# Eight places for gathered rows, and the row work in three pipelines over chunks, in a graph network kernel

## The chip, the cores and the metric

The kernel is one program on one core of a Trainium2 chip. The metric is the device time of one execution in microseconds (us). PE is the matrix engine (TensorE), DVE the vector engine (VectorE), ACT the scalar engine (ScalarE), POOL is GpSimd, SP the engine that issues plain DMAs (SyncE). In the rows PEld is PE's weight load, and SPq the issue of a DMA by SP.

## What is computed

N = 6250 rows of 128 features, and 206,250 edges (100,000 random pairs in both directions and a loop on each row), sorted by destination. Two networks follow each other, both with a residual; g(.) is a layer norm without gain, then relu. Cut to what matters:

```python
h = relu(layernorm(x)); x = x + L0(h)      # L0: two rounds with edge features
h = relu(layernorm(x)); x = x + L1(h)      # L1: mean of the neighbours

# L0
ef  = relu(concat(h[row], h[col]) @ ei_w1 + ei_b1) @ ei_w2 + ei_b2      # 64 per edge
ew  = sigmoid(ef @ ew_w + ew_b)
out1 = layernorm(gelu(gcn(h, W1, b1, ew))) * g1 + b1n
ef  = layernorm(ef + relu(concat(out1[row], out1[col], ef) @ eu_w1 + eu_b1) @ eu_w2 + eu_b2)
ew  = sigmoid(ef @ ew_w + ew_b)
out2 = layernorm(gelu(gcn(out1, W2, b2, ew))) * g2 + b2n
# gcn: deg = segment_sum(ew, col) + 1; sum over edges of dinv[row] * ew * dinv[col] * (x @ W)[row], own row too

# L1
c = segment_sum(h[src], dst) / max(count, 1)
b = concat(h, c) @ W + bias
out = relu(b / max(norm(b), 1e-12))
```

## The kernel before

Rows lie in SBUF as 128 partitions of NT = 49 rows each, row p*49+t on partition p (127 partitions are full, the last holds 27), so that a whole matrix is a tile of 128 x 6272 values. Edges are handled in G = 404 groups of 512 (GE), U = 4 groups a step, STEPS = 101 steps. The stages run one after another, each a block in which every engine has its own program, joined by semaphores, and a barrier behind it.

1. **Setup**: loads, layer norm of x by chunks of TB = 4 tiles, tables `tab_p`, `tab_q` and others written to memory.
2. **edge_round(False)**, the first edge stage. For each step POOL issues 16 indirect gathers of 128 rows (L715), four for each group u, into `rows_gat`, which has U = 4 places. SP stores the gathered rows to `kept_d` for later (`keep_rows`, wait L699, store L700), and loads for each group the row of relative destinations (L745, into `rel_row`) and a window of 32 table rows (L748, into `win`), after the group's place is free (`used`, a PE or DVE counter). ACT or DVE makes a one-hot matrix of the window (L992, L996 by ACT in the first stage, L774 by DVE in the second). PE multiplies it with the window and adds the gathered rows. DVE and ACT go on with the edge's small network down to the weight of the edge. PE adds up degrees (L939), two steps behind.
3. **gcn**: `degrees`, `transpose_project` of the scaled rows into the accumulator `acc`, **sum_kept_round** (the rows kept in `kept_d` come back by SP's DMAs, L1101 and L1107, and are summed per destination by PE, DVE and POOL), `project_acc` (49 times: DVE copies a tile out of `acc`, L1613; PE multiplies it, L1599; ACT copies it to `h_sb`, L1630), then scale, bias and gelu over the whole matrix (L1698, L1699, L1704).
4. `layernorm` (L1437 to L1460, each instruction over all 6272 values), `transpose_project` with u1 and with u2 (L1491 to L1553, chunks of 4 tiles), each followed by `store_tables` (L1644).
5. **edge_round(True)**, the second edge stage: wider rows (192 + 128 values) and three more PE products for each tile of edges (L906, L914, L924, L925).
6. gcn again, with x loaded anew inside `project_acc` (L1586, L1588), `layernorm` twice (L1458 adds to x), `split_rows` (x to memory, L1280; three bf16 parts of h; codes for the count).
7. **count_round** (L1313 to L1426), the neighbours' mean of L1, PE at work throughout.
8. `project_acc` with x fetched from memory (L1576), scale, own part, norm and residual over the whole matrix (L1732 to L1747), output by one DMA of 127 partitions and one of a single partition (L1757, L1759).

In the edge stages the order between engines is this. POOL may gather step it once ACT has copied the step's indices to `idx` (`next_indices`, in the middle of ACT's step it-1, and behind PE's step it-2), and group u once its place is used up by step it-1 and its rows are stored:

```python
pool.wait_ge(s_idx, it + 1)
for u in range(U):
    pool.wait_ge(free, done(it * U + u - U))
    if not first:
        pool.wait_ge(s_keep[u], 16 * it)
```

SP's step it runs over u: wait for the four gathers of (it-1, u), store them, wait until (it-1, u) is used, load relative row and window of (it, u). Everything that SP issues goes through one queue, in order.

Of the kernel before, what the change touches and what calls it, by code (L numbers as in the profile page):

```python
# [16 lines left out]
def build(nc, x, src, dst, W1, b1, W2, b2, ln1_g, ln1_b, ln2_g, ln2_b, ei_w1, ei_b1, ei_w2, ei_b2,  # L17
# [46 lines left out]
    with ctx:  # L64
# [25 lines left out]
        rows_gat = counts_sb[:, 0:U * SUB * (PR + D)].rearrange("p (u j f) -> p u j f", u=U, j=SUB)  # L90
        assert U * SUB * (PR + D) <= NT * D and WE <= P
# [39 lines left out]
        rel_rows = pieces[:, o5:o5 + U * GE].rearrange("p (u e) -> p u e", u=U)  # L131
        o5 += U * GE
        rel_row = rel_rows[ED:WE, :, :]
# [15 lines left out]
        hot = pieces[:, o5:o5 + U * SUB * WIN].rearrange("p (u j w) -> p u j w", u=U, j=SUB)  # L149
        o5 += U * SUB * WIN  # L150
        win = sb("win", [P, U, PR])
# [10 lines left out]
        te = pieces[:, o5:o5 + 2 * SUB * ED].rearrange("p (s j f) -> p s j f", s=2, j=SUB)  # L162
        o5 += 2 * SUB * ED
        uT = pieces[:, o5:o5 + 2 * GE].rearrange("p (s e) -> p s e", s=2)
        o5 += 2 * GE
        assert o5 <= o_idx and o6 <= o_idx
# [22 lines left out]
        u1 = sb("u1", [P, D])  # L189
        u2 = sb("u2", [P, D])  # L190
# [39 lines left out]
        s_gat = [[sem(f"rows_in{u}_{j}") for j in range(SUB)] for u in range(U)]  # L230
        s_win = [sem(f"window_in{u}") for u in range(U)]
# [11 lines left out]
        s_keep = [sem(f"rows_kept{u}") for u in range(U)]  # L243
# [35 lines left out]
        all_sems = [s_load, s_store, s_pool, s_dve, s_act, s_pe, s_idx, *sum(s_gat, []), *s_win, s_hotT, s_hot, s_t,  # L279
                    s_relu, s_u, s_urelu, s_z, s_zcp, s_sum, s_acc, s_stage, s_sig, s_sqrt, s_kept,  # L280
                    *s_keep, s_sq, s_oh, s_look, s_pick, s_w, s_hit, s_built, s_count, s_prod, s_staged, s_fold, s_pads, s_dsts, s_srcs, *s_x,
                    s_weights, s_consts, s_bias, s_rel, s_relq, s_srcq, s_span, s_stats, s_var, s_scaled, s_norm, s_turn,
                    s_turned, s_proj, s_tab, s_col, s_cols]
# [66 lines left out]
        with nc.Block() as block:  # L350
# [60 lines left out]
            def _(act):  # L411
# [53 lines left out]
                load(u1[:, :], eu_w1[0:D, :])  # L465
                load(u2[:, :], eu_w1[D:2 * D, :])
# [59 lines left out]
            def _(dve):  # L526
# [118 lines left out]
                for u in range(U):  # L645
                    nc.vector.tensor_copy(win[0:ED, u, ED:PR], pd[1][0:ED, 0:D])
# [50 lines left out]
        def keep_rows(sp, it, u, keep):  # L697
            for j in range(SUB):
                sp.wait_ge(s_gat[u][j], 16 * (it + 1))  # L699
            sp.dma_start(kept_d[ds(it * U + u, 1), :, :].rearrange("o p (j d) -> (o p) j d", d=D),  # L700
                         rows_gat[:, u, :, keep:keep + D]).then_inc(s_keep[u], 16)
# [741 lines left out]
        def layernorm(v, scratch, gain=None, shift=None, relu_to=None, before=None, add_to=None):  # L1443
            with nc.Block() as block:
                @block.vector
                def _(dve):
                    link = chain(dve, s_dve)
                    for op in before or ():
                        link(op())
# [334 lines left out]
```

## Time and profile before

| | us |
|---|---|
| median of 3 runs (9374.41 to 9407.74) | 9377.26 |
| profiled execution, its own time | 9398.28 |
| its span, first to last instruction | 9396.5 |
| PE busy in the span | 6004.7 (64%) |
| DVE busy | 4054.0 (43%) |
| POOL busy | 3468.3 (37%) |
| ACT busy | 2877.3 (31%) |
| moved by DMA | 1008.85 MB, mean 107 GB/s |

The span is what the profile's rows are set against. The execution's own time is 1.8 us longer, and lies 21 us above the median of the runs. Busy time does not count register work, semaphore waits or the issue of plain DMAs. Since the stages follow each other, shares over the whole span say little; each stage has to be read by itself.

### The profile page before, as it was taken

The page shows a single profiled execution, that of the slowest core. Times are in us where ns is not written, and L with a number is a line of the kernel's source. Part 1 is how long each engine was busy: PE and PEld are TensorE (multiplying, and loading weights), DVE is VectorE, ACT ScalarE, POOL GpSimd, SP SyncE. Part 2 cuts the span into 40 slices and gives each one's busy share as a digit, 9 for nine tenths or more (in the row PEclk, how much of TensorE's full clock was granted, in tenths as well). Part 3 has the DMA queues.
Part 4 walks back from the last instruction along what each step waited for, and adds up shares of the span by engine and source line. Part 5 has one row for each costly group of instructions (what it writes and reads, how often), then busy time and mean ns, then how long its engine had stood idle before and what let it go on. Part 6 is the DMA issues. An engine that isn't in the chain of part 4 may idle for free. (4 is left out here: it accounts for less than half of the span.)

```text
span 9396.5 us, 195924 instructions
## 1 busy us (share of the span) xinstructions
PE 6004.7 (64%) x47627; PEld 4515.6 (48%) x47627; DVE 4054.0 (43%) x19475; ACT 2877.3 (31%) x5542; POOL 3468.3 (37%) x4865
## 2 busy tenths in 40 slices
PE   1333333333333885788888888888886786099992
PEld 1333333333333774455555555555554675088871
DVE  2233332333324887222222222222223885788863
ACT  1222222222222553222222222222222554166651
POOL 0555555555553110344444444444443111012220
PEclk7555555555555666566666666666767676599995
DMA  2433333434333772444444444444443774000000
GB/s 62 120 108 109 108 109 107 109 109 109 109 109 100 221 219 89 120 120 120 119 118 122 115 122 122 122 121 121 125 119 90 213 224 137 22 1 0 0 0 27
DMA packets 897329, 1008.85 MB, mean 107 GB/s; under 512 B 157684, under 2 KB 688729, under 8 KB 896446
## 3 DMA queue, kind: packets, MB, share of 16 engines
q1 hardware_dynamic: 738832, 583.22, 20.9%
q0 software_dynamic: 155136, 423.83, 16.7%
q10 hardware_dynamic: 3296, 1.04, 0.1%
q8 instruction: 27, 0.44, 0.0%
q14 instruction: 38, 0.31, 0.0%
HBM read 767.92 MB, written 239.70 MB: 107 GB/s over the span
## 5 line engine op out<-in xcount | busy, mean ns | idle before, releaser
L715 POOL DMA_INDIRECT counts<-tab_pr,idx x1616 | 1539.2, 952 | 2036.5 <-issue 965.9
L715 POOL DMA_INDIRECT counts<-tab_p,idx x1616 | 1533.6, 949 | 1405.6 <-DMA kept_d<-counts 678.1
L953 PE MATMUL pz<-win,pieces 32*128 32x64 f32 x3232 | 775.8, 411 | 1094.6 <-issue 931.8
L953 PEld LDWEIGHTS pz<-win,pieces 32*128 32x128 f32 x3232 | 723.9, 321 | 1142.4 <-issue 1136.1
L785 DVE BATCH_NORM_STATS2 st<-pz 128x6 f32<-128x64 f32 x1616 | 252.7, 219 | 2142.4 <-remote 1224.4
L924 PE MATMUL pz<-wz,pieces 96*128 96x65 f32 x3232 | 767.6, 327 | 261.7 <-ACT pieces L1022 261.7
L992 ACT ACTIVATE pieces<-pieces,iota_col 32x512 f32<-32x512 f32 x404 | 289.0, 715 | 2071.6 <-DMA win<-tab_q 1627.1
L1022 ACT ACTIVATE pieces<-pu,eub 128x512 f32<-128x512 f32 x404 | 277.5, 687 | 1929.4 <-PE pu L914 833.1
L939 PE MATMUL pd<-pieces,wts 128*2 128x32 f32 x6464 | 377.8, 238 | 716.1 <-DVE acc L845 476.1
L914 PE MATMUL pu<-pieces,win 96*128 96x512 f32 x808 | 640.7, 886 | 228.3 <-issue 206.3
L924 PEld LDWEIGHTS pz<-wz,pieces 96*128 96x128 f32 x3232 | 644.9, 247 | 294.5 <-ACT pieces L1022 294.2
L925 PE MATMUL pz<-wv,pieces 128*128 128x65 f32 x3232 | 784.0, 332 | 0.0
L939 PEld LDWEIGHTS pd<-pieces,wts 128*2 128x2 f32 x6464 | 335.6, 107 | 892.3 <-DVE acc L845 613.3
L831 DVE TENSOR_SCALAR pieces<-iota_row,rel 128x32 f32<-128x32 f32 x3232 | 574.0, 246 | 257.3 <-issue 252.2
L1350 PE MATMUL pz<-counts,pieces 128*128 128x286 bf16 x4557 | 682.5, 284 | 0.1
L925 PEld LDWEIGHTS pz<-wv,pieces 128*128 128x128 f32 x3232 | 648.6, 248 | 0.0
L1264 POOL TENSOR_TENSOR acc<-acc,pieces 128x32 f32 x808 | 198.5, 246 | 1180.1 <-issue 1076.6
L901 PE MATMUL pt<-pieces,win 32*64 32x512 f32 x808 | 590.0, 818 | 0.0
L1414 POOL TENSOR_TENSOR acc<-acc,staged_sums 128x11 f32 x806 | 188.1, 233 | 1067.1 <-issue 954.2
L1325 DVE TENSOR_SCALAR pieces<-cell_ids,tmpb 128x540 bf16<-128x540 f16 x1612 | 571.7, 355 | 0.0
L791 DVE TENSOR_TENSOR pieces<-counts,pz 128x256 f32<-128x256 f32 x404 | 169.5, 420 | 837.9 <-remote 565.9
L1350 PEld LDWEIGHTS pz<-counts,pieces 128*128 128x128 bf16 x4557 | 442.0, 97 | 101.5 <-ACT counts L1377 0.4
(281 smaller groups left out, 10005.0 us busy)
## 6 DMA issues: line engine op xcount, KB each, us to landing
kept_d<-counts SPq DMA_DIRECT2D x808, 256.0 KB
counts<-kept_d SPq DMA_DIRECT2D x808, 256.0 KB
pieces<-rel_d SPq DMA_DIRECT2D x808, 64.0 KB
counts<-srcp_d SPq DMA_DIRECT2D x808, 64.0 KB
counts<-tab_p,idx POOLq DMA_INDIRECT x1616
counts<-tab_pr,idx POOLq DMA_INDIRECT x1616
win<-tab_qs SPq DMA_DIRECT2D x404, 24.0 KB
win<-tab_q SPq DMA_DIRECT2D x404, 8.0 KB
```

Of the source, the lines that this page charges most:

```text
L715: pool.indirect_dma_start(out=rows_gat[:, u, j, 0:width], out_offset=None, in_=table, in_offset=bass.IndirectOffsetOnAxis(ap=idx[:, par, u ...
L831: last = nc.vector.tensor_scalar(hot[:, u, j, :], iota_row[:, :], rel[:, ds(i * SUB + j, 1)], None, ALU.is_equal)
L901: nc.tensor.matmul(pt[u % 2][0:ED, :], win[ED:WE, u, 0:ED], tT[ED:WE, u, :], start=False, stop=True, skip_group_check=True).then_inc(s_t, 1)
L914: nc.tensor.matmul(pu[u % 2][:, :], win[0:WE, u, ED:PR], tT[0:WE, u, :], start=False, stop=True, skip_group_check=True).then_inc(s_u, 1)
L924: nc.tensor.matmul(o, tT[0:WE, u, j * P:(j + 1) * P], wz[0:WE, :], start=True, stop=False)
L925: last = nc.tensor.matmul(o, uT[:, u % 2, j * P:(j + 1) * P], wv[:, :], start=False, stop=True)
L939: last = nc.tensor.matmul(pd[u % 2][0:2, u // 2 * WIN:(u // 2 + 1) * WIN], wts[:, u, j, :], hot[:, u, j, :], start=(j == 0), stop=(j == SU ...
L953: last = nc.tensor.matmul(pz[u % 2][:, j * ED:(j + 1) * ED], tT[ED:WE, u, j * P:(j + 1) * P], win[ED:WE, u, 0:ED], start=True, stop=True)
L992: nc.scalar.activation(apart, rel_row[:, u, :], ACT.Square, bias=iota_col[ED:WE, 0:1], scale=-1.0).then_inc(s_sq, 1)
L1022: nc.scalar.activation(uT[:, u % 2, :], pu[u % 2][:, :], ACT.Relu, bias=eub1[:, 0:1]).then_inc(s_urelu, 1)
L1325: last = nc.vector.tensor_scalar(hit_c[:, g % 2, j, :], cell_ids[:, :], code[:, ds(i * 2 + j, 1)], None, ALU.is_equal)
L1350: last = nc.tensor.matmul(pz[par][:, 0:CN], h3[:, k, t, :], counts[:, par, t, :], start=(t == 0 and k == 0), stop=(t == NT - 1 and k == 2))
```

## The change

**Edge stages.** The gathered rows, relative rows and windows get 2 x U = 8 places: a parity of the step is added to each (`rows_first`, `rows_again`, `rel_rows`, `win`; `win` moves into `tmpb`, the one-hot and `te` tiles to the end of `pieces`). The four semaphores of a group's gathers become one that counts to 64. POOL waits for the use and the store of step it-2. ACT copies the indices of step it+1 at the start of its step it, after the gathers of step it-1 have landed. SP loads relative rows and windows of step it+1 in its step it. The loops have two steps in a body. The part of the windows that is the same for all (`wu`) is kept apart and copied eight times at the start of the second edge stage.

**Row work.** `project_acc`, `layernorm`, `store_tables`, `split_rows` and the blocks between them go. In their place stand `finish_first`, `finish_second` and `finish_last`, each one block in which 13 chunks of four tiles pass from engine to engine: POOL copies four tiles out of `acc` (`fetch_acc`), PE multiplies them, DVE scales each tile (one instruction a tile, from PSUM), ACT does the gelu, DVE the statistics (`bn_stats`, one a tile), ACT the normalizing (one a tile), DVE gain and shift, PE the transposes and the products (u1 and u2 side by side, 256 wide, as `u12`). The variances are made in two halves of the chunks. Tables, x and the output are stored in four pieces as they come ready. In `finish_second` POOL also adds a row to x, takes the rests of the bf16 split and makes the codes. The reload of x moves into the second `sum_kept_round`, on SP behind the first load.

```diff
-        def keep_rows(sp, it, u, keep):
-            for j in range(SUB):
-                sp.wait_ge(s_gat[u][j], 16 * (it + 1))
+        def keep_rows(sp, rows, it, par, k, u, keep):
+            sp.wait_ge(s_gat[par][u], 16 * SUB * (k + 1))
...
-            def step(it, par, first):
+            def step(it, par, k, first):
                 pool.wait_ge(s_idx, it + 1)
                 pool.nop(nofuse=True)
                 for u in range(U):
-                    pool.wait_ge(free, done(it * U + u - U))
-                    pool.nop(nofuse=True)
                     if not first:
-                        pool.wait_ge(s_keep[u], 16 * it)
+                        pool.wait_ge(free, done((it - 2) * U + u))
+                        pool.nop(nofuse=True)
+                        pool.wait_ge(s_keep[par][u], 16 * k)
                         pool.nop(nofuse=True)
...
+                    def step(it, par, k):
+                        firsts = bases_of(SP, it + 1)
+                        for u in range(U):
+                            keep_rows(sp, rows, it - 1, 1 - par, k - 1 + par, u, width)
+                            sp.wait_ge(used, done((it - 1) * U + u))
+                            windows_of(it + 1, 1 - par, k + par, u, firsts)
...
-                    def next_indices(it, par):
-                        act.wait_ge(s_z, done((it - 1) * U - 1))
+                    def next_indices(it, par, k):
+                        for u in range(U):
+                            act.wait_ge(s_gat[par][u], 16 * SUB * k)
+                        act.nop(nofuse=True)
...
                     load(0, 0)
+                    if x_again:
+                        sp.wait_ge(s_pads, 1)
+                        sp.dma_start(x_sb[0:FULL, :, :],
+                                     x[0:FULL * NT, :].rearrange("(p t) d -> p t d", t=NT)).then_inc(s_x[0], 16)
+                        sp.dma_start(x_sb[FULL:FULL + 1, 0:REST, :],
+                                     x[FULL * NT:N, :].rearrange("(p t) d -> p t d", p=1)).then_inc(s_x[0], 16)
                     two_by_two(sp, step)
+                    if x_again:
+                        sp.wait_ge(s_x[0], 32)
...
+        def scale_aggregates(dve, c, bias):
+            a, n = CHUNKS[c]
+            dve.wait_ge(s_aggr, c + 1)
+            for k in range(n):
+                last = nc.vector.scalar_tensor_tensor(h_sb[:, a + k, :], pt[c % 2][:, k * P:(k + 1) * P],
+                                                      dinv[:, a + k:a + k + 1], rowv[:, bias, :], ALU.mult, ALU.add)
+            last.then_inc(s_aggs, 1)
...
+        def finish_first():
...
+                    for c in range(NC):
+                        multiply_acc(pe, c, staged_, w1[:, :])
+                        if c >= 8:
+                            turn_rows(pe, c - 8, s_aff, 2)
+                        if c >= 9:
+                            project(c - 9)
+                    for c in range(NC - 8, NC + 1):
+                        if c < NC:
+                            turn_rows(pe, c, s_aff, 2)
+                        project(c - 1)
...
+                    for c in range(NC + 1):
+                        if c < NC:
+                            scale_aggregates(dve, c, 0)
+                        if c >= 1:
+                            lane_statistics(dve, c - 1, s_gelu, 1, h_sb, lanes, s_stats)
+                        if c == HALF:
+                            dve.wait_ge(s_stats, HALF)
+                            variance(dve, s_var, 0, lanes, mean_, gap_, var_)
...
+                        if c >= HALF + 2:
+                            affine(c - HALF - 2)
+                        if c >= HALF + 4:
+                            take(c - HALF - 4)
...
+        def finish_last():
...
+                    for k, (a, b) in enumerate(PIECES):
+                        sp.wait_ge(s_tab, LAST_OF[k])
+                        sp.dma_start(out[0:FULL * NT, :].rearrange("(p t) d -> p t d", t=NT)[:, a:b, :],
+                                     x_sb[0:FULL, a:b, :]).then_inc(s_store, 16)
```

## Rows read from the trace of the kernel before

**Rows 1.** Stages: length, busy PE, PEld, DVE, ACT, POOL; PEclk, DMA share, GB/s.
```profile
235.00:2965.00 2730.00, 967.58 (x6464) 893.24 (x6464) 838.12 (x3333) 594.82 (x1011) 1533.62 (x1616) 0.50 0.40 109
3633.00:3841.00 208.00, 70.22 (x392) 59.73 (x392) 98.72 (x93) 55.24 (x110) 0.00 (x0) 0.59 0.16 47
3841.00:7238.00 3397.00, 2889.18 (x14544) 1845.74 (x14544) 947.03 (x5353) 838.32 (x1312) 1539.17 (x1616) 0.68 0.43 120
7287.00:7902.00 615.00, 497.26 (x8888) 424.39 (x8888) 522.08 (x3536) 341.31 (x607) 99.22 (x404) 0.69 0.70 216
7902.00:8190.00 288.00, 30.08 (x98) 22.86 (x98) 161.54 (x85) 23.77 (x56) 2.44 (x1) 0.50 0.06 25
9166.00:9397.00 231.00, 49.92 (x245) 41.09 (x245) 69.40 (x71) 31.65 (x79) 0.00 (x0) 0.54 0.07 28
7930.00:8028.00 98.00, 8.90 (x30) 6.61 (x29) 3.54 (x13) 4.16 (x15) 0.00 (x0) 0.50 0.06 27
```

**Rows 2.** The page's groups: busy us, mean ns of one | idle before, releaser.
```profile
L715 POOL DMA_INDIRECT counts<-tab_pr,idx x1616 | 1539.2, 952 | 2036.5 <-issue 965.9
L715 POOL DMA_INDIRECT counts<-tab_p,idx x1616 | 1533.6, 949 | 1405.6 <-DMA kept_d<-counts 678.1
L1264 POOL TENSOR_TENSOR acc<-acc,pieces 128x32 f32 x808 | 198.5, 246 | 1180.1 <-issue 1076.6
```

**Rows 3.** Waits, all of the span: us in total, times, longest.
```profile
ACT pieces L992 <- DMA win<-tab_q: 1627.1, 316, 17.6
DVE st L785 <- remote: 1224.4, 102, 18.3
POOL counts L715 <- DMA kept_d<-counts: 678.1, 182, 8.0
```

**Rows 4.** Timeline of the second edge stage around a run of gathers: start, us.
```profile
5319.37 0.60 PE L896 MATMUL pt<-ident,counts 128*64 128x128 f32 x4
5321.37 0.94 POOL L715 DMA_INDIRECT counts<-tab_pr,idx  x1 [10.15 <-ACT idx L1027]
...
5324.04 0.60 PE L896 MATMUL pt<-ident,counts 128*64 128x128 f32 x4
...
5335.11 0.94 POOL L715 DMA_INDIRECT counts<-tab_pr,idx  x1 [0.30 <-issue]
...
5338.74 0.62 DVE L785 BATCH_NORM_STATS2 st<-pz 128x6 f32<-128x64 f32 x4 [12.43 <-remote]
```

**Rows 5.** SP's line L700: duration in ns, minimum/median/maximum, of a register move.
```profile
L700 SPq MOVE kept_d<-counts x800: 1/29/1503, 255.8 to 7193.0; - x160
```

**Rows 6.** Timelines of the row work: single instructions.
```profile
3697.52 6.69 DVE L1439 TENSOR_TENSOR h_sb<-h_sb,s 128x6272 f32<-128x6272 f32 x1
...
3743.68 0.69 DVE L1530 COPY pieces<-pt 128x512 f32<-128x512 f32 x1 [4.89 <-PE pt L1491]
...
3803.99 0.65 PE L1491 MATMUL pt<-ident,pieces 128*128 128x128 f32 x4
...
3804.48 1.06 PE L1500 MATMUL pu<-u,pieces 128*128 128x128 f32 x8
...
3828.90 0.27 SPq L677 DMA_DIRECT2D base_sb<-base_d  x1
...
8042.32 5.43 ACT L1704 ACTIVATE h_sb<-h_sb 128x6272 f32<-128x6272 f32 x1 [12.21 <-DVE h_sb L1699]
```

**Rows 7.** Timelines: x at the start, x loaded again, and who waited.
```profile
6.32 78.92 SPq L382 DMA_DIRECT2D counts<-in_x_dram  x4
...
7904.14 2.44 POOL L1581 MEMSET counts<- 32x2816 f32 x1 [3.25 <-POOLq L291]
...
7906.60 0.26 SPq L1586 DMA_DIRECT2D counts<-in_x_dram  x1
...
8028.86 6.69 DVE L1698 TENSOR_TENSOR h_sb<-h_sb,dinv 128x6272 f32<-128x6272 f32 x1 [90.16 <-PEq L291]
```

**Rows 8.** Timeline: the issue of the output's store.
```profile
9276.34 0.26 SPq L1757 DMA_DIRECT2D out_dram<-counts  x1
```

More of the change, by code:

```diff
@@ L730, in edge_round @@
             width = PR if update else ED
+            rows = rows_again if update else rows_first
             gtab, wtab = (tab_pr, tab_qs) if update else (tab_p, tab_q)
@@ L846, in add, with step @@
                                                 ALU.add).then_inc(s_acc, 1)
-                    def step(it, behind, last):
+                    def step(it, par, k, behind, last):
                         if behind > 1:
@@ L1467, in layernorm, with root, normalize @@
-            end_stage()
+                    def root(h):
+                        a, b = HALVES[h]
+                        act.wait_ge(s_var, 5 * h + 5)
+                        nc.scalar.activation(var_[:, a:b], var_[:, a:b], ACT.Sqrt, bias=eps_ln[:, 0:1]).then_inc(s_sqrt, 1)
+                    def normalize(c):
+                        a, n = CHUNKS[c]
+                        act.wait_ge(s_scaled, 2 if c < HALF else 4)
+                        for t in range(a, a + n):
+                            last = nc.scalar.activation(h_sb[:, t, :], h_sb[:, t, :], ACT.Identity,
+                                                        bias=shift_[:, t:t + 1], scale=rstd_[:, t:t + 1])
+                        last.then_inc(s_norm, 1)
@@ new lines, in take @@
+                    def take(c):
+                        a, n = CHUNKS[c]
+                        if n > 2:
+                            act.wait_ge(s_proj, c + 1)
+                            nc.scalar.activation(both[:, a + 2:a + n, :], banks[c % 2][1][:, 0:(n - 2) * 2 * D].rearrange(
+                                "p (t f) -> p t f", f=2 * D), ACT.Copy).then_inc(s_tab2, 1)
+                    act.preload_act_table(ACT.Gelu)
+                    for c in range(NC):
+                        gelu(act, c)
+                        if c == HALF:
+                            root(0)
+                        if c >= HALF + 1:
+                            normalize(c - HALF - 1)
+                        if c >= HALF + 2:
+                            copy_turned(act, c - HALF - 2, turned_)
+                        if c >= HALF + 3:
+                            take(c - HALF - 3)
```

836 lines of the change are left out of this document (551 added, 285 removed).

## The prediction

> **What bounds the kernel now.** I read the stages first [rows 1], because they follow each other behind barriers and each has its own limit. The two edge stages take 2730 and 3397 us, 65% of the span: 27.0 and 33.6 us a step of 101. The three stretches of row work take 208, 288 and 231 us, 727 together. The change touches only these and the second sum stage (615 us); setup, the count and the rest stay.
>
> In the edge stages I look at POOL, since a gather is one instruction of 0.95 us [rows 2], and in a run of them 12 starts lie from 5321.37 to 5335.11, so 1.25 us each [rows 4]. Sixteen a step cost 20.0 us: this is the floor of a step whatever else is done. In the first stage no engine is near its own limit (PE busy 35%, DVE 31%, ACT 22%, POOL 56%) [rows 1]; it is a loop of waits. POOL waits 678 us for the stores of kept rows, and ACT 1627 us, 16 a step, for the window, which SP may ask for only when the same place has been used a step before [rows 2, 3]. In the second stage PE is busy 85% at a granted clock of 0.68, so it lies near PE's limit [rows 1], and POOL waits 10 us for ACT's index copy before a run of gathers [rows 4].
>
> The rows show a second thing. Between runs of gathers a group of PE's work takes 4.67 us (5319.37 to 5324.04). During the run DVE then sits 12.43 us before L785 with the releaser "remote", for values that PE had long made, and goes on at 5338.74, 2.7 us after the last gather of the run had ended; such waits make 1224 us [rows 3, 4]. A plain register move on SP has a median of 29 ns and a maximum of 1503 [rows 5]. I read this as: while POOL issues gathers back to back, semaphores and small instructions elsewhere come late. More places don't cure this; they make the runs longer, 16 in a row.
>
> In the row work DVE goes over whole matrices, 6.69 us each time, while the others stand still: PE and ACT are busy 30 and 24 us of the 288 [rows 1, 6]. In the second stretch DVE sits 90.16 us before L1698, until 8028.86, for x that was asked for at 7906.60; the DMA share is 0.06 at 27 GB/s meanwhile, one engine of 16 [rows 1, 7]. The output is asked for at 9276.34, and the span ends 120 us later; its share is the same [rows 1, 8].
>
> **Prices.** DVE takes 6.69 us for 6272 values and 0.69 for 512 [rows 6], so about 0.16 fixed and 1.04 ns a value: 0.29 for one tile of 128. I use 0.29 for each scaling and each `bn_stats`. ACT takes 5.43 for 6272 [rows 6], 0.87 ns a value; with the same fixed part 0.60 for a chunk and 0.27 for a tile. PE turns four tiles in 0.65 and multiplies them in 1.06 at full clock, twice that at half; 256 wide costs 2.1 [rows 6]. POOL's copy of 512 values out of `acc` isn't in the trace. By the memset (2.44 for 2816 columns, 0.87 ns) it is 0.6 [rows 7], by the addition of 32 columns in 0.246 scaled up 16 times it is 3.9 [rows 2]. I take 1.2, nearer the memset, since the addition is so short that it is mostly its fixed part.
>
> **First row work, 208 us.** The reset of the windows from 3828.90 on stays, 12 us [rows 6]; 196 are replaced. DVE's share of a chunk is four scalings, four statistics, two additions and half a take: 1.2 + 1.2 + 1.4 + 0.4 = 4.2, times 13 is 54 us. ACT has 0.6 + 1.1 + 0.6 + 0.4 = 2.7, 35 us. PE has 3.8 at full clock, 50 us, and 99 at half; but it starts to turn only behind the eighth multiplication, at some 20 us, and has 13 x 2.75 = 36 to 72 us left from there. So 60 to 100 with the last store; I take 86. Gain 110, bounds 90 and 135.
>
> **Second, 288 us.** DVE: 4.2 without the take, 1.2 for the second statistics, 0.7 each for split and own part, so 6.4 a chunk, 83 us. ACT: 0.6 + 1.1 + 1.1 + 0.6 + 0.6 + 0.6 = 4.6, 60 us and a few table loads of 1.28. The second norm can't start until half of the first is done, some 20 us. I take 105; with POOL's operations at 3.9 us (three a chunk) it would be 152, and POOL the bound; DVE's work alone 85. Gain 183, bounds 136 and 200.
>
> The Trainium skill (SBUF — State Buffer, SBUF: two separate sides) says that a GpSimd operation and a DVE operation with two inputs from SBUF lock each other out of a port pair for the whole instruction. Here DVE has some 26 such operations of 0.69 beside POOL's; by that rule the stretch would be 18 to 30 us longer. No row of this trace tests it with operations of this size.
>
> **Third, 231 us.** The output still goes out as 127 partitions, so 120 us remain, in four parts one after another. The first part needs half of the norms: eight chunks of multiplying, scaling, squaring and summing at about 2.5 to 3 us, the root, and three chunks of normalizing and adding x, 36 to 45 us. I take 160 in all. Gain 71, bounds 50 and 85.
>
> **x in the second sum stage.** The load of x took 122 us on one engine (7906.60 to 8028.86) [rows 7]. It is now issued behind the first loads of `sum_kept_round`, on the same queue as all later ones, which use 16 engines and need that one too. At the start of the kernel SP itself stood 78.92 us issuing four such pieces [rows 7]. So the second step's loads land when x has: the stage stands about 110 us (bounds 0, if queues let them past, and 120). Of the 288 us before, 90 were this same transfer; it is moved, not hidden.
>
> The Trainium skill (DMA: Bandwidth & Descriptors, Why a DMA increments its semaphore by 16 and not by 1) gives 127 partitions one engine and 128 all sixteen; the trace agrees, with a share of 0.06.
>
> **First edge stage, 27.0 us a step.** With eight places windows and gathers are asked for a step ahead, so the window's and the store's waits go. Late next is SP's queue and every semaphore during POOL's run. SP loses 12 of some 60 instructions of a step (four waits become one, four times). If half of its work fits in the 20 us run and the rest follows, a step is 20.0 plus 3 to 5. I take 24.5: 2.5 x 101 = 255 us gained. Bounds: the floor of 20.4, 670 gained; and 28, 100 lost, if the runs of 16 hold up more than those of 4 to 12 now.
>
> **Second edge stage, 33.6.** PE has the work of 28.6 us a step at the clock granted now (2889 us of 101 steps). Runs of 12 become runs of 16, and in them PE is the one held up: what better asking gives, the longer run takes. I take 0. Bounds: PE never waits, 28.6, 500 gained (more if the clock rises with it: 4.67 us a group is 20.4 a step with degrees); 35.5, 190 lost. The eight copies of `wu` are 3 us.
>
> **Sum.** -110 - 183 - 71 + 110 - 255 + 0 = -509. On the profiled execution's own time, 9398, this is 8889; the median lies 21 lower, so 8870.
>
> **Rivals.** *Forecast* (48%): row work as above, runs of gathers still hold the others up: 8600 to 9080.
>
> *POOL's issue sets both edge stages* (26%): the late semaphores are harmless once everything is a step ahead. The first stage falls to 20.4 to 22 and the second to 29 to 30, by 500 to 670 and 350 to 500; with 253 from the rows the time is 7950 to 8300, and 8370 to 8620 if only one of the two stages gets there. For it: no other engine is above 35% in the first stage. Against: L785's 1224 us of late releases, which come within the runs and not from a lack of places.
>
> *The edge stages gain nothing* (15%): the first stays at 26 to 27.5, only the rows pay: 9080 to 9330.
>
> *Longer runs cost more than the rows save* (8% slower, 3% same). Place: PE and DVE in runs of 16, and SP, which now asks for windows behind stores that wait for a whole group's gathers. The rows save 253 in net; it decides from 1.25 us a step over both stages. At 28 and 35.5 us the time is 9377 - 253 + 290 = 9410. Against: in the first stage 44% of POOL's time is idle, and the relaxed waits can't lengthen that.
>
> Beside these, x hidden after all would take 110 from any of them.
>
> **Range.** From 8150, inside the second rival, to 9250, inside the third. The forecast alone spans 8600 to 9080. A difference under 0.5% (47 us) couldn't be told from none: faster 0.88, same 0.04, slower 0.08.
>
> **What would show it.** In the profile after: runs of 16 gathers at 1.25 us in both stages; L992's wait for windows gone; "remote" waits before DVE's L785 still above 1000 us (if they are gone, the second rival holds). A sum stage of about 725 us with a DMA share of 0.06 over its first 110 us. Row stretches of 98, 105 and 160 us, the last one ending in 120 us of output at 0.06. I am wrong if a POOL copy takes over 3 us, if the first stage's step isn't between 22 and 26.5, or if the second's PE clock leaves 0.6 to 0.75.

## The result, and the profile after

The changed kernel takes 10709.41 us (median of 10 runs) against 9394.54 for the kernel before, measured beside it; the ratio is 1.139, 95% interval 1.137 to 1.142. It is slower by 14%, on the other side of the forecast and outside the range of 8150 to 9250.

The stages of the changed kernel, with the columns of [rows 1]:

```profile
236.00:2963.00 2727.00, 976.00 (x6384) 922.70 (x6384) 785.66 (x3279) 573.73 (x1010) 1534.96 (x1616) 0.50 0.40 109
3632.00:3757.00 125.00, 62.69 (x321) 52.63 (x311) 61.70 (x182) 49.44 (x101) 17.57 (x30) 0.72 0.28 78
3757.00:8679.00 4922.00, 3838.72 (x14544) 2433.66 (x14544) 952.47 (x5353) 853.68 (x1311) 1536.08 (x1616) 0.52 0.30 83
8728.00:9458.00 730.00, 488.89 (x8885) 415.80 (x8886) 521.32 (x3536) 344.44 (x605) 99.24 (x398) 0.67 0.59 186
9458.00:9586.00 128.00, 53.73 (x250) 43.49 (x249) 93.11 (x232) 73.23 (x160) 73.65 (x54) 0.62 0.08 32
10562.00:10710.00 148.00, 15.14 (x98) 13.23 (x98) 28.92 (x79) 23.66 (x65) 13.45 (x13) 0.57 0.11 44
```

Set against [rows 1]: first edge stage 2727 (was 2730), first row work 125 (208), second edge stage 4922 (3397), second sum stage 730 (615), second row work 128 (288), the last stretch 148 (231). That is -3 - 83 + 1525 + 115 - 160 - 83 = 1311; the spans differ by 1313. So the rows and x together gained 211 us, and the second edge stage alone lost 1525, 15 us in each of its 101 steps. PE executes the same 14544 instructions there as before, but its granted clock is 0.52 where it was 0.68, and it is busy 78% where it was 85%. Of the 1525 us, 950 are PE's work taking longer (busy 3839 us instead of 2889), and 575 are PE standing (1083 instead of 508).

One step of this stage after, in stretches (columns as above):

```profile
5999.00:6007.00 8.00, 8.00 (x41) 5.51 (x40) 2.34 (x15) 1.31 (x3) 6.08 (x7) 0.50 0.50 138
6007.00:6011.00 4.00, 1.74 (x22) 1.14 (x19) 0.41 (x2) 1.56 (x2) 3.08 (x4) 0.50 0.56 156
6011.00:6022.00 11.00, 3.18 (x6) 0.89 (x6) 0.48 (x1) 0.00 (x0) 6.01 (x7) 0.50 0.49 139
6022.00:6031.00 9.00, 9.00 (x29) 5.74 (x29) 1.93 (x11) 1.62 (x3) 0.00 (x0) 0.50 0.11 32
6031.00:6040.00 9.00, 9.00 (x31) 5.74 (x30) 2.26 (x13) 2.96 (x5) 0.00 (x0) 0.50 0.14 42
6040.00:6047.00 7.00, 7.00 (x26) 5.11 (x25) 1.93 (x11) 1.06 (x3) 0.00 (x0) 0.50 0.02 5
```

The first three stretches are the run of gathers and the 3 us behind it. In the third PE completes 6 instructions in 11 us, where it does some 30 in 9 us afterwards. From then on it is busy without a gap, and at half clock. The timeline of the same step shows what the run delays:

```profile
5999.09 0.95 POOL L734 DMA_INDIRECT counts<-tab_pr,idx  x1 [28.58 <-ACT idx L1075]
...
6006.15 1.86 PE L980 MATMUL pd<-pieces,wts 128*2 128x32 f32 x32
...
6017.90 0.95 POOL L734 DMA_INDIRECT counts<-tab_pr,idx  x1 [0.30 <-issue]
...
6022.41 0.59 ACT L1065 ACTIVATE pieces<-pt 64x512 f32<-64x512 f32 x1 [13.84 <-remote]
...
6027.66 1.06 PE L937 MATMUL pt<-ident,counts 128*64 128x128 f32 x4
...
6036.57 1.06 PE L937 MATMUL pt<-ident,counts 128*64 128x128 f32 x4
...
6046.46 0.21 ACT L1075 ACTIVATE idx<-pieces 128x16 int32 x1
6047.70 0.95 POOL L734 DMA_INDIRECT counts<-tab_pr,idx  x1 [28.86 <-issue]
```

Sixteen gathers run from 5999.09 to 6018.85. L980, the 32 small degree products that end PE's step, falls 7 us into the run. A group of PE's work then takes 8.91 us (6027.66 to 6036.57), where it took 4.67 in [rows 4]. The next run starts right behind ACT's index copy at the head of its step, 48.6 us after the last one.

### The profile page after: what moved, and what is told of

Same layout as the page of the kernel before. It is cut to its first block and busy times, and to the rows that moved or that the text cites. A ratio compares the mean times of both kernels' runs of the same rounds, so it can differ in the third digit from the quotient of the medians.

```text
span 10709.5 us, 189950 instructions
## 1 busy us (share of the span) xinstructions
PE 6935.3 (65%) x47480; PEld 5110.5 (48%) x47480; DVE 3868.4 (36%) x19700; ACT 2908.4 (27%) x5616; POOL 3566.5 (33%) x4937
## 5 line engine op out<-in xcount | busy, mean ns | idle before, releaser
L993 PE MATMUL pz<-tmpb,pieces 32*128 32x64 f32 x3232 | 802.2, 390 | 1587.3 <-issue 1559.5
L993 PEld LDWEIGHTS pz<-tmpb,pieces 32*128 32x128 f32 x3232 | 758.2, 314 | 1623.5 <-issue 1612.1
L820 DVE BATCH_NORM_STATS2 st<-pz 128x6 f32<-128x64 f32 x1616 | 252.7, 219 | 2979.1 <-PE pz L966 2567.3
L942 PE MATMUL pt<-pieces,tmpb 32*64 32x512 f32 x808 | 791.4, 1058 | 322.3 <-issue 322.3
L826 DVE TENSOR_TENSOR pieces<-counts,pz 128x256 f32<-128x256 f32 x404 | 167.4, 414 | 1889.4 <-remote 1826.7
L1042 ACT ACTIVATE pieces<-pieces 32x512 f32<-32x512 f32 x404 | 252.7, 625 | 2115.0 <-remote 1966.3
L955 PE MATMUL pu<-pieces,tmpb 96*128 96x512 f32 x808 | 814.8, 1112 | 5.6 <-issue 5.6
L937 PE MATMUL pt<-ident,counts 128*64 128x128 f32 x1616 | 450.0, 407 | 474.5 <-issue 443.0
L1065 ACT ACTIVATE pieces<-pt 64x512 f32<-64x512 f32 x404 | 239.0, 592 | 1859.3 <-PE pt L942 982.1
L947 PEld LDWEIGHTS pu<-ident,counts 128*128 128x128 f32 x1616 | 286.6, 212 | 854.5 <-issue 854.5
L937 PEld LDWEIGHTS pt<-ident,counts 128*64 128x64 f32 x1616 | 262.5, 166 | 809.5 <-issue 775.9
L947 PE MATMUL pu<-ident,counts 128*128 128x128 f32 x1616 | 456.2, 426 | 173.1 <-issue 173.1
```

The costliest lines, as they stand in the source:

```text
L820: nc.vector.bn_stats(st16[:, u * SUB + j, :], z[:, j, 0:ED])
L937: nc.tensor.matmul(pt[u % 2][0:ED, j * P:(j + 1) * P], rows[:, par, u, j, 0:ED], ident[:, :], start=(j == 0), stop=False, is_transpose=Tru ...
L942: nc.tensor.matmul(pt[u % 2][0:ED, :], win[ED:WE, par, u, 0:ED], tT[ED:WE, u, :], start=False, stop=True, skip_group_check=True).then_inc( ...
L947: nc.tensor.matmul(pu[u % 2][:, j * P:(j + 1) * P], rows[:, par, u, j, ED:PR], ident[:, :], start=(j == 0), stop=False, is_transpose=True, ...
L955: nc.tensor.matmul(pu[u % 2][:, :], win[0:WE, par, u, ED:PR], tT[0:WE, u, :], start=False, stop=True, skip_group_check=True).then_inc(s_u, 1)
L993: last = nc.tensor.matmul(pz[u % 2][:, j * ED:(j + 1) * ED], tT[ED:WE, u, j * P:(j + 1) * P], win[ED:WE, par, u, 0:ED], start=True, stop=True)
```

## The experiments

Ten runs take the change and the kernel's clock apart, and five (at the end) look for a faster kernel. The step times of the second edge stage are from the first to the last gather in the trace, divided by 101: 33.3 before, 47.9 in the changed kernel; the first stage 26.8 in both. The kernel before ran at 9336 to 9664 us beside these runs, on four different chips, so times and steps from different chips are compared only with care. The runs idx_late, idx_later, warm_mid, gather_32, gap and quarter_degree are one execution each. Counts of rises of the clock, and the places of runs against the degree products, are from 5000 to 7000 us of each trace.

**Runs of four instead of sixteen.** POOL waits again for the step just before, with the eight places kept, first in the second edge stage alone:

```diff
-                        pool.wait_ge(free, done((it - 2) * U + u))
+                        pool.wait_ge(free, done((it - (1 if table is tab_pr else 2)) * U + u))
```

> The changed kernel, but in the second edge stage alone POOL gathers group u of a step only once PE has used group u of the step just before it (the changed kernel waits for the step two before). Eight places, merged semaphores, two-step loop bodies and everything else stay. Theory 1 (a run of 16 gathers back to back holds PE up, and the clock then stays at its lower level): the runs become four of four gathers, the second stage falls from 48 us a step to 28 to 34, the granted clock there rises from 0.52 to over 0.6, and the time falls to 8700 to 9250. Rival (the two-step body, the places or the merged semaphores cost it): still 45 to 49 us a step and 10500 to 10750.

Measured: 9506.98 us, ratio 1.020 (1.014 to 1.026); 36.7 us a step. One wait takes back 11.2 of the 14.6 us. So two-step bodies, places, merged semaphores and the tiles' new addresses are cleared of nearly all of the loss. But it stays above the expected 34, and a thousand us of the stage show why:

```profile
5000.00:6000.00 1000.00, 989.55 (x3861) 634.91 (x3860) 250.13 (x1427) 226.36 (x350) 408.45 (x431) 0.52 0.40 109
```

PE is busy 99% of the time and still at half clock. My theory 1 (short runs, busy PE, so a high clock) is right on the waiting and wrong on the clock. Over the whole stage PE stands only 80 us, but its work takes 3650:

```profile
3750.00:7480.00 3730.00, 3650.06 (x14474) 2341.88 (x14474) 932.83 (x5309) 851.04 (x1308) 1532.34 (x1616) 0.53 0.40 109
```

**The same in both stages.**

```diff
-                        pool.wait_ge(free, done((it - 2) * U + u))
+                        pool.wait_ge(free, done((it - 1) * U + u))
```

> As the run before it, in both edge stages. Theory 1: the second stage as there; the first, where nothing is near its limit and PE stays at the lower clock anyway, falls from 26.8 to 21 to 25 us a step, since the runs of four let semaphores through: 200 to 500 us under the run before it. Rival (the first stage is bound by something other than long runs, for instance by gaps in POOL's work): 27 to 30 us a step, 0 to 300 us above it.

Measured: 9395.03, ratio 1.007 (1.004 to 1.010); the first stage 25.8 us a step instead of 26.8, the second 36.1. Only some 100 us come from the first stage, and 25.8 lies outside both what theory 1 had (21 to 25) and what the rival had (27 to 30). The edit didn't do there what it was meant to do: 87% of the first stage's gathers still come in runs of 12 to 16 (99% in the changed kernel, 58% in the kernel before), as one of 16 from 1502.28 and one of 12 from 1528.42. So what runs of four would do in the first stage is not tested, here or in the runs below that build on this one.

**The place of the run.** ACT's index copy in the second stage goes from the start of the step to behind the second group:

```diff
-                        if not (first or last):
+                        if not update and not (first or last):
                             next_indices(it + 1, 1 - par, k + par)
...
+                            if update and u == 1 and not (first or last):
+                                next_indices(it + 1, 1 - par, k + par)
```

> The changed kernel, but in the second edge stage ACT copies the next step's indices in the middle of its step, after the work on its second group, as the kernel before did; runs stay 16 gathers long. Theory 1: the length counts and not the place: 46 to 50 us a step in the second stage, 10600 to 10850 in all. Rival (it is the place of the run, at the start of ACT's step, that makes it fall on PE's work badly): under 40 us a step, under 9900.

Measured: 9630.18, and 37.7 us a step, with runs of 16 as in the changed kernel. The rival holds: moving one copy of 0.21 us is worth 10 of the 14.6 us, more than 1000 us. Stretches of this kernel, from one batch of degree products (at 6013.90) over the run (6022.37 to 6042) and past the next (6051.50):

```profile
6013.00:6022.00 9.00, 9.00 (x69) 5.46 (x68) 4.31 (x24) 3.68 (x7) 0.00 (x0) 0.86 0.16 45
6022.00:6030.00 8.00, 7.39 (x49) 5.53 (x50) 2.52 (x13) 3.44 (x5) 5.81 (x7) 1.00 0.58 162
6030.00:6042.00 12.00, 2.69 (x12) 1.05 (x10) 0.00 (x0) 0.00 (x0) 9.26 (x10) 0.75 0.52 146
6042.00:6051.00 9.00, 4.92 (x18) 3.91 (x18) 3.11 (x20) 1.16 (x2) 0.04 (x1) 0.50 0.21 65
6051.00:6060.00 9.00, 9.00 (x72) 5.87 (x72) 3.90 (x21) 4.11 (x7) 0.14 (x1) 0.88 0.16 49
```

The run holds PE up just as long, 12 instructions in 12 us. But the clock is up from the degree products until PE has starved in the run, 17.8 us on average after each rise, and down between run and degree products. In the changed kernel the degree products fall into the run, and the clock they raise is spent while PE can do nothing. From here on theory 2: **the clock in this stage rises only on the small dense degree products, and falls when a run starves PE; what counts is how much of PE's work lies between the two.** In the traces' clock records the kernel before has 50 rises in 60 steps, this one 47 in 53, the changed one 18 in 41, all of them 1.1 to 3.7 us after the first degree product of a step. The clock then stays up 15.4, 17.8 and 3.4 us on average.

The whole stage of this kernel shows that the length of the run has a price of its own, which the higher clock hides in part:

```profile
3749.00:7600.00 3851.00, 2626.22 (x14544) 1723.35 (x14544) 949.32 (x5355) 835.84 (x1311) 1530.88 (x1616) 0.71 0.38 106
```

PE's work takes 2626 us here and PE stands 1225. In the kernel before it is 2889 and 508, in pace_again 3650 and 80, in the changed kernel 3839 and 1083. Breaking the run takes away the standing, moving it takes away most of the slow clock; either gives back most of the loss, so the two gains can't be added.

**The copy behind the third group.**

```diff
-                            if update and u == 1 and not (first or last):
+                            if update and u == 2 and not (first or last):
```

> The changed kernel with ACT's index copy in the second edge stage after the work on the third group of a step (at the start in the changed kernel: 47.9 us a step; after the second group: 37.7). Runs stay 16 gathers long. If it is the run's place against the degree products: the run now begins when PE is some two thirds through its step at the upper clock, so more of PE's work is done before the run, 34 to 38 us a step, a clock of 0.7 or more, 9250 to 9700. If the copy after the second group was a chance hit: anything over 40.

Measured: 10018.36, 41.5 us a step, clock 0.63. The expectation (34 to 38) was missed, and by its own words over 40 makes the place behind the second group a chance hit. The place matters, but this one is worse than the one before it: the run begins 13.5 to 22 us behind the degree products instead of 8 to 13, and the clock rose in only 28 of 48 steps. I can't derive the time of a place in advance.

**The row work alone.** All of the new row work and the x load, with the old edge stages:

```diff
-            step(1, 1, 0, True)
...
-                        pool.wait_ge(free, done((it - 2) * U + u))
+                    pool.wait_ge(free, done(it * U + u - U))
...
-        rows_again = counts_sb[:, 0:2 * U * SUB * (PR + D)].rearrange("p (s u j f) -> p s u j f", s=2, u=U, j=SUB)
+        rows_gat = counts_sb[:, 0:U * SUB * (PR + D)].rearrange("p (u j f) -> p u j f", u=U, j=SUB)
```

> The three pipelines, the x load inside the second sum stage and all the row work of the changed kernel, with the edge stages of the kernel before: four places, its semaphores, its waits, its one-step bodies. If the whole loss lies in the second edge stage: stages of 26.8 and 33.3 us a step, and a time 180 to 220 us under the kernel before, ratio 0.977 to 0.981. Rival (the changed row work or the tiles laid elsewhere cost the edge stage too): the second stage above 36 us a step and a time above the kernel before.

Measured: 9094.08, ratio 0.975 (0.971 to 0.978), 26.9 and 32.6 us a step. The loss lies wholly in the edge part, and the row part by itself makes a faster kernel, by slightly more than the 180 to 220 us expected (242).

**A quarter of the degree products.** On the kernel just shown, three of four tiles of edges left out of the degrees in the second stage:

```diff
-                        for j in range(SUB):
+                        parts_of = 1 if update else SUB
+                        for j in range(parts_of):
...
-                                                    start=(j == 0), stop=(j == SUB - 1))
+                                                    start=(j == 0), stop=(j == parts_of - 1))
```

> The kernel with the new row work and the old edge stages, in the second edge stage with a quarter of the degree products (the weights of three of four tiles of edges are left out of the degrees): PE has 24 small instructions a step less. Theory 2 (the clock rises only on these dense small products): 8 of them don't lift it any more, the granted clock falls from 0.73 to near 0.5, and the step rises from 32.6 to 36 to 40 us although there is less work: ratio 1.01 to 1.06 to the kernel before, where it was 0.975. Rival (the clock follows PE's share of busy time): 31 to 32.6 us, ratio 0.96 to 0.975.

Measured: 9516.55 beside 9363.48 for the kernel before, ratio 1.016; 36.8 us a step instead of 32.6, with less work. The whole stage:

```profile
3720.00:7520.00 3800.00, 3694.75 (x12137) 2309.56 (x12138) 961.24 (x5374) 854.35 (x1322) 1555.12 (x1616) 0.50 0.38 107
```

PE is busy 97% of 3800 us, and not one rise of the clock falls in 5000 to 7000. This is the clearest run: the clock doesn't follow PE's share of busy time here, and with the batch cut to a quarter the rises are gone. The Trainium skill (TensorE: Matmul & The Clock Gate, Part 1: The HAM clock gate) says that the gate follows how busy PE has been. The edge stage of this run doesn't agree; the changed kernel's count stage, with other products (bf16), does:

```profile
9586.00:10562.00 976.00, 935.70 (x7781) 752.48 (x7781) 772.36 (x3230) 586.01 (x1644) 187.65 (x806) 0.98 0.00 0
```

A full batch doesn't suffice either. In pace_again each step has all of its 32 degree products in one piece of 1.9 us, and the clock rose only 10 times in 54 steps; a run of four gathers begins 0.9 to 1.0 us behind the start of each batch there. In rows_only, where no run begins within 8 us, it rose 59 times in 62 steps. In idx_later none begins within 13 us, and it rose 28 times in 48. So nearly every rise has a batch just before it; why one batch lifts the clock and the next doesn't is not shown.

**Added products that nobody reads.** In the changed kernel after the second group of each step:

```diff
+                    def warm(n):
+                        for _ in range(n):
+                            nc.tensor.matmul(pd[0][64:66, 256:256 + WIN], ident[:, 0:2], ident[:, 0:WIN],
+                                             start=True, stop=True)
...
+                            if update and u in (1,):
+                                warm(16)
```

> The changed kernel with work added: in the second edge stage PE does 16 small products of constants (32 instructions, shaped like the degree products, to PSUM that nobody reads) after the second group of each step. In every trace so far the clock in this stage rises only 1.3 to 3.6 us after the degree products have begun; in the changed kernel POOL's run of 16 gathers is then under way and the clock is lost again 5 us after they began. Theory 2 (the run starves PE and the clock is lost with it; dense small products bring it back): with such products behind the run the clock stays up until the next run, and the step falls from 48 to 36 to 43 us although work is added; 9400 to 10200. Rival (the clock follows something else, for instance how busy PE is): 48 to 51 us a step, 10700 to 10950.

Measured: 10547.02, 46.8 us a step. The clock rises, to 0.60 over a thousand us (39 rises in 42 steps instead of 18 in 41), and the step gets shorter by 1.2 us although 32 instructions are added; it is between the two expectations. The products come only some 8 to 13 us before the next run, so little of PE's work lies between. That they raise the clock is shown; that the place was good is not.

The same on the old edge stages with the new row work:

> The edge stages of the kernel before with the new row work, and the 16 constant products after the second group of a step in the second stage. Theory 2: a second chance for the clock in each step; the step falls from 32.6 to 27 to 31.5 us, 0 to 500 us under the same kernel without them. Rival: they cost 1 to 1.9 us a step, 100 to 190 us more.

Measured: 9907.0, ratio 1.026 (1.024 to 1.028), 40.8 us a step and a clock of 0.60. A clear miss. The step can't be set against rows_only's 32.6 as it stands: that ran on the chip where the kernel before takes 9336 us, this one where it takes 9664. The ratios, each to the kernel before on the same chip, went from 0.975 to 1.026, so the products cost some 5%. PE's share of busy time hardly differs (84% of a thousand us, 81% in rows_only), at 0.60 instead of 0.73. That the products moved the step to a worse phase is my guess; no run shows it.

**What in a run holds PE up.** Each gather fetches 32 rows instead of 128 in both stages; the other rows are left as they were:

```diff
-                            out=rows[:, par, u, j, 0:width], out_offset=None, in_=table,
-                            in_offset=bass.IndirectOffsetOnAxis(ap=idx[:, par, u * SUB + j:u * SUB + j + 1], axis=0)
+                            out=rows[0:GR, par, u, j, 0:width], out_offset=None, in_=table,
+                            in_offset=bass.IndirectOffsetOnAxis(ap=idx[0:GR, par, u * SUB + j:u * SUB + j + 1], axis=0)
```

> The changed kernel with each gather fetching 32 rows instead of 128 in both edge stages (the other 96 rows of each tile are left out and keep what they held); the number of gathers, the waits and PE's work stay. If what holds the others up in a run is the writing or moving of the rows' descriptors, the gathers or the hold-up shrink: the second stage falls under 40 us a step, the first under 24. If it is the issue of a gather as such, whatever its size: 1.25 us each, and 46 to 49 us a step as in the changed kernel.

Measured: 10788.82, 49.2 us a step, with half of the stage's traffic:

```profile
L736 POOL DMA_INDIRECT counts<-tab_pr,idx x1616: 861/867/1028, 3723.2 to 8689.2; - x180
```

A gather takes 0.87 us with a quarter of the rows (0.95 with all), and the step is no shorter. So it isn't the rows' bytes or the load of the DMA engines; what is left is the issue of the instruction itself.

> The changed kernel, in the second edge stage with 20 empty instructions of POOL ahead of each gather, so that a run of 16 is drawn out and its gathers no longer follow at 1.25 us. If the density of the issue is what starves PE: PE goes on during the run, the longest waits of DVE and ACT with the releaser remote shrink, and the step is under 44 us although POOL has more to do. If any 16 gathers cost the same: 46 to 50 us. If the empty instructions take over 1.5 us a gather, POOL itself would set the step (16 x 2.75 = 44).

```diff
+                        if table is tab_pr:
+                            for _ in range(20):
+                                pool.nop(nofuse=True)
                         pool.indirect_dma_start(
```

Measured: 10696.68, 48.1 us a step; but in its trace the gathers still follow at 1.25 us, so the empty instructions cost nothing there. The test didn't make the run any thinner and says nothing. What in the issue delays the other engines stays open.

**Toward a faster kernel.** POOL's wait of pace_both (runs of four in the second stage), `warm(16)` after each of the first three groups in the second stage:

```diff
+                            if update and u in (0, 1, 2):
+                                warm(16)
```

> The kernel with runs of four gathers in both edge stages, with the same 16 constant products after each of the first three groups in the second stage. There PE was busy 95 to 99% and the clock mostly at its lower level. Theory 2: the clock stays up, the step falls from 36 us to 23 to 30, and the time to 8100 to 8800. Rival: the clock stays down, the products cost 3 x 1.9 us a step, 41 us, 9900 to 10000.

Measured: 9024.85, ratio 0.934 (0.932 to 0.937), a step of 33.1 us at a clock of 0.80. Far from the 23 to 30 expected, since PE again waits between: busy 89%, where without these products it was 95 to 99. The same with the loads of x and the output in two parts:

```diff
-                        sp.dma_start(out[0:FULL * NT, :].rearrange("(p t) d -> p t d", t=NT)[:, a:b, :],
-                                     x_sb[0:FULL, a:b, :]).then_inc(s_store, 16)
+                        for p0, p1 in ((0, 112), (112, FULL)):
+                            sp.dma_start(out[p0 * NT:p1 * NT, :].rearrange("(p t) d -> p t d", t=NT)[:, a:b, :],
+                                         x_sb[p0:p1, a:b, :]).then_inc(s_store, 16)
```

> The fastest kernel so far (runs of four gathers in both edge stages, constant products after three groups, new row work; ratio 0.934), with every load of x and every part of the output split in a DMA of 112 partitions and one of 15 instead of one of 127. If 127 partitions on one engine is what makes the second sum stage stand 114 us and the end take 120: both go nearly, 190 to 280 us with what the start gains, ratio 0.905 to 0.915. Rival (the rest of the row work or other engines set these ends): under 60 us.

Measured: 8732.16, ratio 0.934 (0.929 to 0.939) on a chip where the kernel before took 9363.48 instead of 9663.6. The expected ratio (0.905 to 0.915) was missed, the expected gain (190 to 280 us) just passed. The ratio didn't move, the time did, by 293 us: the steps are the same, 25.6 and 33.1, and the start ends at 137 instead of 238 us. So between these two chips the second stage's step of this kernel didn't change, while the kernel before differs by 300 us. I then ran three kernels next to each other on one chip:

> Runs of four gathers in both edge stages, new row work, no constant products, and the DMAs of x and the output split in 112 and 15 partitions. Against the next run on the same chip this tells what the constant products are worth: by theory 2 this one is 250 to 400 us slower than the next, with 36 us a step in its second edge stage; if they did nothing, equal or up to 300 us faster. Ratio to the kernel before 0.965 to 0.98.

> The same kernel as warm_split again, on one chip with the others: 33.1 us a step in its second edge stage, 8700 to 8760, ratio 0.90 to 0.935 depending on how the kernel before runs on this chip.

> The new row work, the edge stages of the kernel before, and the split DMAs. rows_only had a ratio of 0.975; the split takes 101 us from the start, 110 from the second sum stage and some 80 from the end, as in warm_split, where the stages show this: ratio 0.94 to 0.95. If these savings were not additive, above 0.96.

Measured beside 9389.86 for the kernel before: without constant products 9093.78, ratio 0.968 (0.963 to 0.973), 36.9 us a step; with them 8734.77, ratio 0.931 (0.927 to 0.935), 32.9 us; the old edge stages with the split 8830.42, ratio 0.941 (0.937 to 0.946). The constant products are worth 359 us on one chip, as theory 2 had it (250 to 400). The best kernel is 7% faster than the one before, and by the two ratios (0.931 over 1.139) 18% faster than the changed one. Nearly all of the 7% is the row work and the split: with the old edge stages these two alone reach 8830.42. The eight places, even when paced, cost 263 us against that (9093.78); the constant products bring them 96 us below it.

## Why the prediction was wrong

**Second edge stage, the step that failed.** I wrote: "what better asking gives, the longer run takes. I take 0", with 35.5 us as the upper bound. It was 48.7, a loss of 1525 us where the sum had 0. I had the mechanism of the hold-up: runs of 16 gathers, semaphores late within them, PE the one held up; a rival to which I gave 8% even named it as a loss. I left out what the run's place does to PE's clock. I priced the stage at "the clock granted now", as if 0.68 were a property of the stage. It went with the place of the runs: those of 12 began 8 to 13 us behind the degree products and those of 4 some 27 to 31, which left 15 us at full clock after a rise. The moved index copy put these products some 7 us into the run. Nearly all of PE's work went to half speed: 35.6 us for four groups, and 38.0 us busy a step instead of 28.6. PE's standing grew too, to 10.7 us a step instead of 5.0. My last check, that I would be wrong "if the second's PE clock leaves 0.6 to 0.75", names the place, but no rival had a time for it; the slower rival had its limit at 35.5 for the same reason. The rows to see it were there: PE's 4.67 us a group against a mean of 33.6 a step, that is, two clocks inside one step.

**First edge stage.** Taken as 24.5, a gain of 255; it was 3 us. The windows' wait is gone, as forecast, and is replaced by another of the same size. Waits after:

```profile
DVE st L820 <- PE pz L966: 2567.3, 351, 15.9
ACT pieces L1042 <- remote: 1966.3, 100, 21.6
DVE pieces L826 <- remote: 1826.7, 100, 22.4
POOL counts L734 <- ACT idx L1075: 1763.0, 99, 29.9
```

ACT's line L1042 waits once a step, 20 us, with the releaser "remote": for the length of a run. DVE's L826 does the same. POOL's waits for the next index copy are 1763 us over both stages, but only 345 of them in the first. Where POOL's waits for stores used to break the run [rows 3], it is now one of 16, in which next to nothing goes through, and the rest of the step comes behind it. I had let half of the work fit into the run. How much of the step the run's length makes is open, since pace_both left the runs long in this stage. What I looked for in "remote" waits was wrong in its place: those before DVE's statistics went (L785's 1224 us before, 65 at L820 after), since they became plain waits for a slow PE. By my own sign ("if they are gone, the second rival holds") I would have concluded that the late semaphores are harmless; the stretches above show the opposite.

**The x load.** Right, with a stall of 110 forecast and 115 measured. Timeline of the second sum stage after:

```profile
8732.47 0.29 SPq L1168 DMA_DIRECT2D counts<-in_x_dram  x1
8732.80 57.83 SPq L1170 DMA_DIRECT2D counts<-in_x_dram  x1
...
8857.81 0.72 ACT L1188 ACTIVATE pieces<-counts,neg_p 128x512 f32<-128x512 bf16 x1 [123.31 <-DMA counts<-srcp_d]
```

SP stands 58 us in the issue, ACT waits 123 us for the loads behind x, and no other engine does anything. With 112 and 15 partitions it is over: in warm_split the start is 101 us shorter, with a DMA share of 0.42 instead of 0.22, and ACT's longest wait for these loads is 17.9 us instead of 123.3. The Trainium skill (DMA: Bandwidth & Descriptors, Why a DMA increments its semaphore by 16 and not by 1) gives 127 partitions one engine, and by the same rule 112 get sixteen; the shorter start and wait agree with it.

**The row work.** Right in direction, with the gain of the first stretch at 83 (forecast 110), just outside its bounds of 90 to 135, of the second at 160 (183, bounds 136 to 200), of the last at 83 (71, bounds 50 to 85). Mis-sized was ACT's tile, 0.41 us where I scaled it to 0.27. POOL's copy was 1.13 (forecast 1.2):

```profile
3722.85 1.63 ACT L1643 ACTIVATE h_sb<-h_sb,pieces 128x128 f32<-128x128 f32 x4
```
```profile
L1749 DVE TENSOR_TENSOR h_sb<-h_sb,rowv 128x512 f32<-128x512 f32 (+1 forms) x13 | 16.1, 1239 | 7.6 <-ACT h_sb L1817 7.5
L1509 POOL COPY counts<-acc 128x512 f32<-128x512 f32 (+1 forms) x13 | 14.7, 1131 | 7.5 <-PE pt L1517 4.0 <-POOLq L312 3.5
```

DVE's operation with two inputs from SBUF (L1749) has a mean of 1.24 us, but most of its 13 take 0.69, as the same shape does in the first stretch (L1598), when POOL is done. The long ones, 0.97 to 4.47 us, all run beside a POOL instruction that reads SBUF:

```profile
9502.58 5.68 POOL L1708 TENSOR_SCALAR ew<-ew 128x1616 f32<-128x1616 f32 x1
9502.82 4.47 DVE L1749 TENSOR_TENSOR h_sb<-h_sb,rowv 128x512 f32<-128x512 f32 x1
9507.33 0.69 DVE L1752 TENSOR_TENSOR counts<-counts,h_sb 128x512 f32<-128x512 f32 x1
```

Not every one beside POOL is slow, as the last line shows. The Trainium skill (SBUF — State Buffer, SBUF: two separate sides) says that such a pair of operations lock each other out of a shared port pair for the whole instruction; the trace agrees only in part. The cost is some 9 us over L1749 and L1752, where I had worked out 18 to 30 by the page.

**Code or the two-step bodies** play at most a small part: pace_again keeps them all and stays only 3.4 us a step above the kernel before, at a clock of 0.52.

## What to carry to other kernels

A mean clock of 0.68 is a mix of two speeds: before moving work that starves PE, look in one step where the clock rises and where it falls, and price the step at both. More buffers let an issuing engine gather its work in one long run. Where that run holds up the others, pace it by the consumer instead of letting it run ahead, and look in the trace whether the runs did get shorter; here even the paced places lost against the old ones. And split a DMA over an awkward number of partitions before moving it under something else.

## What the runs showed of the hardware that I had not expected

- PE busy 97 to 99% with float32 products stayed at or near the lower of its two clock levels (0.50 in quarter_degree, 0.52 in pace_again). Where the clock rose in the kernel before, idx_late and the changed one, a batch of 32 small instructions (128x2 by 128x32, 1.8 us) had begun 1.1 to 3.7 us before, but not every batch was followed by a rise (10 rises in 54 steps in pace_again, 59 in 62 in rows_only).
- A run of gathers holds the others up whatever they move: 32 rows or 128, 49.2 and 47.9 us a step.
- 20 empty instructions of POOL ahead of a gather cost nothing that the trace shows.
- The kernel before differs by 3.5% between four chips (9336 to 9664 us). The one with constant products kept its step between three of them (33.1, 33.1 and 32.9 us). Why the one depends on the chip and the other not is open.
- A DVE operation with two inputs from SBUF took up to 4.47 us beside a POOL instruction that reads SBUF, and 0.69 where POOL was idle.
